# A macaron block on 8 cores: the opening reordered, with weights laid out by 128-column block

## The chip, the cores and the metric

One Trainium2 chip, all 8 of its cores, one launch. The metric is the device time of the slowest core in microseconds, as the median of three runs. The 8 cores run the same program and don't talk to each other: cores 0 to 3 take the first row of the batch and cores 4 to 7 the second, and each core owns a quarter of every 128-token group of its row.

## The reference

The block is feed-forward, attention, feed-forward, each behind a layer norm, on x of shape (2, 1024, 256), all in fp32:

```python
x = x + 0.5 * ffn(layernorm(x), SU_ug, SU_dp, Wscale_ug, Wscale_dp, W_up, W_gate, W_down)
x = x + attention(layernorm(x), Wq, Wk, Wv, Wo)      # 16 heads of 128, causal, ALiBi, clip
x = x + 0.5 * ffn(layernorm(x), ...)                 # the same weights again

def ffn(x, ...):                                     # hidden 256, inner 1024
    x = fwht(x * SU_ug) / 64                         # normalized Walsh-Hadamard transform
    up   = x @ W_up.T   * (Wscale_ug[:1024] * 64)
    gate = x @ W_gate.T * (Wscale_ug[1024:] * 64)
    x = fwht(silu(gate) * up * SU_dp) / 64
    return x @ W_down.T * (Wscale_dp * 64)
```

## The kernel before

Tokens lie on the 128 partitions in 8 tiles of 128; each core computes the first feed-forward part for all 1024 tokens of its row, in two groups of 512 (four tiles each), since attention needs all keys. The rest is done for its own 256 tokens.

**Precision.** Every matrix product is three: each operand is split into a rounded fp32r part, HI, and the remainder, LO, and `mm3` (L69, L70, L71) adds HI x HI, HI x LO and LO x HI. ACT makes the HI copy, and DVE (from PSUM) or POOL (weights, from SBUF) subtracts to get LO. Most stages are such a chain: PE, ACT copy, DVE remainder, PE.

**The order.** `schedule()` writes out one list of steps, and each engine goes through the same list and does its own part of each step, in that order. So an engine that waits in one step holds all its later ones. Semaphores count finished steps.

**The opening, group 0.** SP issues x of group 0 in four transfers of one tile (L774), two chunks of gate and up weights (L771), the down weights (L777), four more chunks, x of group 1 (L780), three attention weights (L766) and the bias table. ACT's queue loads the vectors, the Hadamard table, the identity and the row scales. PE runs four fp32 products on zeros (L993). DVE computes layer norm statistics (L399 to L406), POOL the reciprocal root (L413), DVE applies it (L421). PE turns y (L434), ACT and DVE take it out of PSUM with the signs (`signed`, L443 and L454), PE multiplies by the Hadamard table (L483), ACT and DVE take that out (`y_t`, L491 and L497). This goes in halves of two tiles. ACT splits gate/up weights (`ug_split`, L1096), POOL makes their remainder (L816).

**The down weights** are transformed once: row scale (`dn_scale`, L648), two butterfly stages (`dn_sum`, two operations of half the elements each, L654 and L655), a split (`dn_split`, ACT L1101, DVE and POOL L658), and the Hadamard product over 128 on PE in four folds (`dn_fold`, L1014), each taken out by ACT (L1107) and DVE (L1226) (`fold_out`). Columns 0 to 159 of the scale and the stages are DVE's and columns 160 to 255 are POOL's. The finished tile `w_dn` lies in q_abs0 and is spilled to memory for the second feed-forward part.

**The main loop** of the first feed-forward part runs over 16 blocks n: `up_gate` n (24 products in two PSUM bank pairs, used in turn), ACT silu (L519), DVE product `hid` (L530), ACT HI of hid (L524), DVE LO (L534), and `down` n (24 products of 256 columns). Block n of gate/up waits until DVE has made hid of block n-2, which frees its banks:

```python
        if n >= 2:
            e.wait_ge(self.hid_done, n - 1)
```

`hid_t` has four slots, so four gate/up blocks (LEAD = 4) run ahead of the first down block, and afterwards down n is followed by gate/up n + 4. The turn of group 1 follows gate/up 5, and its Hadamard pass follows gate/up 6. The first down block waits for two folds.

## Time and profile before

| | us |
|---|---|
| median of three runs | 314.29 |
| lowest and highest run | 313.06, 315.01 |
| the profiled execution, slowest core | 312.1 |
| its other cores | 307.9 to 312.0 |
| PE busy in it | 291.5 (93%) |
| DVE, ACT, POOL busy | 187.4, 145.0, 102.8 |

The time is that of the slowest core, so the profiled execution is shown for core 3. A busy PE is one that had products in its pipeline; it isn't a PE at its peak. An idle engine costs only where another waits for it, so the busy shares are read stretch by stretch. In the timeline an idle time stands in brackets with what ended it.

### The profile page before, as it was taken

What the parts mean: (1) busy time and instruction counts of PE and PEld (TensorE: products, weight loads), DVE (VectorE), ACT (ScalarE), POOL (GpSimd) and SP (SyncE); (2) the same over time, 40 slices, a digit from 0 to 9 for tenths busy, and PEclk for the clock granted to TensorE, in tenths of its full rate; (3) what the DMA queues carried; (4) which work ended last, traced back from release to release, by engine and by line L of the source; (5) the groups of instructions that cost most, each with busy time, mean ns of one, the idle gap of its engine ahead of it and who ended that gap; (6) DMA issues with size and microseconds to landing.
All of it is one profiled execution on the core that took longest, in us unless ns stands there. A gap on an engine that the chain in (4) does not pass through costs nothing.

```text
span 312.1 us, 4834 instructions; the slowest of 8 cores (307.9 to 312.1 us)
## 1 busy us (share of the span) xinstructions
PE 291.5 (93%) x1824; PEld 258.8 (83%) x1824; DVE 187.4 (60%) x437; ACT 145.0 (46%) x289; POOL 102.8 (33%) x99
## 2 busy tenths in 40 slices
PE   8494799999999999997999999999999999998996
PEld 3383698888888978987988999889987899886896
DVE  4389786435742775776854648638664586316353
ACT  1353444325443437466743646534665265313442
POOL 1499410006160114637225751104547133001000
PEclk9887999999999999997999999999999999999999
DMA  7991006002320000502102330000266000000001
GB/s 155 240 313 41 3 0 271 1 0 73 81 67 2 0 17 10 124 5 87 51 1 67 106 98 2 1 2 26 75 170 235 2 0 2 2 0 0 2 0 36
DMA packets 14183, 18.48 MB, mean 59 GB/s; under 512 B 1104, under 2 KB 13264, under 8 KB 13904
## 3 DMA queue, kind: packets, MB, share of 16 engines
q1 hardware_dynamic: 13584, 17.83, 18.9%
q10 hardware_dynamic: 576, 0.34, 0.6%
q8 instruction: 15, 0.25, 0.4%
q14 instruction: 8, 0.07, 0.1%
HBM read 15.55 MB, written 2.36 MB: 57 GB/s over the span
## 4 chain that ended last, share of the span: by engine, by line
PE 75%; DVE 14%; ACT 4%; DMA 3%; issue 2%; SPq 1%; POOL 1%; POOLq 0%; DVEq 0%
PE bank L69 23%; PE bank L71 22%; PE bank L70 22%; PE bank L903 5%; DMA raw_ug<-in_ug_t 3%; PE bank L483 2%; DVE ffn_hid_t L534 2%; PE bank L1014 1%; DVE ffn_hid L530 1%; DVE p_t L1289 1%; DVE q_abs L658 1%; ACT ffn_hid_t L524 1%; DVE prob L1276 1%; DVE ln_stats L399 1%; POOL ln_rstd L413 1%
## 5 line engine op out<-in xcount | busy, mean ns | idle before, releaser
L838 POOL TENSOR_TENSOR w_split<-w_raw,w_split 128x512 fp32r<-128x512 f32 x32 | 41.3, 1304 | 47.9 <-ACT w_split L1129 47.9
L844 POOL TENSOR_SCALAR prob<-prob,inv_sum 128x128 f32<-128x128 f32 (+7 forms) x32 | 23.9, 747 | 83.8 <-DVE inv_sum L1372 83.7
L69 PE MATMUL bank<-ffn_y_t,w_ug 128*128 128x512 f32 (+1 forms) x100 | 35.8, 358 | 4.4 <-POOL w_ug L816 4.3
L70 PE MATMUL bank<-ffn_y_t,w_ug 128*128 128x512 f32 (+1 forms) x100 | 35.5, 355 | 0.0
L71 PE MATMUL bank<-ffn_y_t,w_ug 128*128 128x512 f32 (+1 forms) x100 | 35.4, 354 | 0.0
L69 PE MATMUL bank<-keys,q_abs 128*128 128x512 f32 (+3 forms) x96 | 33.4, 348 | 0.9 <-DVE minus_max L1276 0.9
L69 PE MATMUL bank<-p_t,value 128*128 128x512 f32 (+1 forms) x96 | 33.4, 348 | 0.6 <-DVE p_t L1289 0.3
L71 PE MATMUL bank<-p_t,value 128*128 128x512 f32 (+1 forms) x96 | 33.3, 347 | 0.0
L70 PE MATMUL bank<-p_t,value 128*128 128x512 f32 (+1 forms) x96 | 33.2, 346 | 0.0
L71 PE MATMUL bank<-keys,q_abs 128*128 128x512 f32 (+3 forms) x96 | 32.9, 342 | 0.0
L70 PE MATMUL bank<-keys,q_abs 128*128 128x512 f32 (+3 forms) x96 | 32.8, 342 | 0.0
L1160 ACT ACTIVATE p_t<-bank 128x512 fp32r<-128x512 f32 (+3 forms) x48 | 21.7, 491 | 19.2 <-PE bank L903 19.1
L1297 DVE TENSOR_TENSOR mixed<-bank,mixed 128x512 fp32r<-128x512 f32 x16 | 11.0, 690 | 32.6 <-ACT mixed L1168 32.6
L530 DVE SCALAR_TENSOR_TENSOR ffn_hid<-bank,vec,ffn_silu 128x512 f32<-128x512 f32 (+1 forms) x24 | 15.8, 660 | 23.1 <-ACT ffn_silu L519 22.9
L1147 ACT ACTIVATE prob<-prob,minus_max 128x128 f32<-128x128 f32 (+7 forms) x32 | 24.8, 776 | 9.9 <-DVE minus_max L1276 9.8
L1289 DVE TENSOR_TENSOR p_t<-bank,p_t 128x512 fp32r<-128x512 f32 (+3 forms) x48 | 25.0, 551 | 4.3 <-ACT p_t L1160 4.3
L524 ACT ACTIVATE ffn_hid_t<-ffn_hid 128x512 fp32r<-128x512 f32 (+1 forms) x24 | 13.5, 562 | 29.4 <-DVE ffn_hid L530 29.4
L1259 DVE TENSOR_SCALAR bank<-bank 128x512 f32<-128x512 f32 (+3 forms) x48 | 25.8, 554 | 0.9 <-PE bank L71 0.6
L534 DVE TENSOR_TENSOR ffn_hid_t<-ffn_hid,ffn_hid_t 128x512 fp32r<-128x512 f32 (+1 forms) x24 | 16.9, 705 | 15.1 <-ACT ffn_hid_t L524 15.1
L69 PEld LDWEIGHTS bank<-ffn_y_t,w_ug 128*128 128x128 f32 x100 | 19.3, 193 | 7.4 <-POOL w_ug L816 4.8
L519 ACT ACTIVATE ffn_silu<-bank,vec 128x512 f32<-128x512 f32 (+1 forms) x24 | 14.8, 617 | 22.8 <-PE bank L71 22.7
L69 PE MATMUL bank<-q_abs,ffn_hid_t 128*128 128x256 f32 x80 | 23.2, 289 | 0.0
(121 smaller groups left out, 761.4 us busy)
## 6 DMA issues: line engine op xcount, KB each, us to landing
w_raw<-in_wq_t SPq DMA_DIRECT2D x8, 256.0 KB, 3.7
w_raw<-in_wk SPq DMA_DIRECT2D x8, 256.0 KB, 2.9
w_dn_spill<-q_abs SPq DMA_DIRECT2D x1, 2048.0 KB, 6.6
w_raw<-in_wv_t SPq DMA_DIRECT2D x8, 256.0 KB, 3.0
w_raw<-in_wo_t SPq DMA_DIRECT2D x8, 256.0 KB, 2.9
q_abs<-w_dn_spill SPq DMA_DIRECT2D x1, 2048.0 KB, 10.6
raw_ug<-in_ug_t SPq DMA_DIRECT2D x4, 256.0 KB, 10.9
raw_dn<-in_dn_t SPq DMA_DIRECT2D x1, 1024.0 KB, 11.8
```

The lines of the kernel that those rows point to most:

```text
L69: nc.tensor.matmul(out, lhs[HI], rhs[HI], start=start, stop=False, **kw)
L70: nc.tensor.matmul(out, lhs[HI], rhs[LO], start=False, stop=False, **kw)
L71: return nc.tensor.matmul(out, lhs[LO], rhs[HI], start=False, stop=stop, **kw)
L524: nc.scalar.activation(self.hid_t[:, n % 4, HI, :], self.hid[:, n % 2, :], ACT.Copy)\
L530: nc.vector.scalar_tensor_tensor(self.hid[:, n % 2, :], self.up_ps[n % 2][:, 0:self.tokens], self.vec[:, j:j + 1], self.silu[:, n % 2, :], ...
L534: nc.vector.tensor_tensor(self.hid_t[:, n % 4, LO, :], self.hid[:, n % 2, :], self.hid_t[:, n % 4, HI, :].bitcast(F32), ALU.subtract)\
L838: nc.gpsimd.tensor_tensor(split(*a, LO), w_raw[:, n % RAW, :], split(*a, HI).bitcast(F32), ALU.subtract).then_inc(w_lo, 1)
L844: nc.gpsimd.tensor_scalar(row, row, inv_sum[:, u % KT:u % KT + 1], 1.0, ALU.mult, ALU.mult)\
L1147: nc.scalar.activation(row, row, ACT.Exp, scale=-1.0, bias=minus_max[:, g:g + 1], accum_out=row_sum[:, g:g + 1]).then_inc(exp_done, 1)
L1160: nc.scalar.activation(turned_place(u, n, HI), turn_bank(k)[:, 0:cols] .rearrange("p (t q) -> p t q", q=P), ACT.Copy).then_inc(t_hi, 1)
L1259: nc.vector.tensor_scalar(ps, ps, CLIP, -CLIP, ALU.min, ALU.max).then_inc(clip_done, 1)
L1289: nc.vector.tensor_tensor(turned_place(u, n, LO), turn_bank(k)[:, 0:cols] .rearrange("p (t q) -> p t q", q=P), turned_place(u, n, HI).bitc ...
```

## The change

- **Layouts.** The host lays out x, the gate/up weights (by block of 128 columns: gate and up of one block together), the down weights and the attention weights so that each partition's part of a transfer is contiguous. The gate/up chunks are now 1, 1, 2, 2 and 2 blocks, and a block waits for its own chunk only.
- **Loads.** x of group 0 comes in two transfers of two tiles: one first on SP's queue, one first on ACT's, ahead of identity, vectors, Hadamard table and row scales. SP goes on with three chunks, the down weights, two chunks, x of group 1 and the bias. The first three attention weights are issued in a later step (`first_weights`), behind the spill, since their tile's place in SBUF has changed.
- **Order.** On ACT the copies of the turned x (`ln1_turn`, `had1`) stand ahead of most weight splits. The cast of the Hadamard table moves from DVE to ACT, as the first step there; the Hadamard scale moves into the table, and DVE scales only one vector.
- **PE.** Three warm-up products instead of four, and four products of 256 columns (`keep_warm` 6) behind the Hadamard pass.
- **Down weights.** Scale and stages are done by DVE alone, in all 256 columns, and spread between the gate/up blocks.
- **Lead.** Six gate/up blocks ahead of the first down block; hid of blocks 4 to 7 goes into the tile of q_abs1 (`early_hid`), free at that time. Down 0 and 1 are followed by gate/up 6 and 7, down 2 and 3 by none, down 4 by gate/up 8 and so on, as before. The turn of group 1 still follows down 1, its Hadamard pass down 2.

```diff
-UG_CHUNKS = [(INTER, 256), (0, 256), (INTER + 256, 256), (256, 256), (INTER + 512, 512), (512, 512)]
-DN_SPLIT = 160
+UG_CHUNKS = [(0, 1), (1, 1), (2, 2), (4, 2), (6, 2)]
+EARLY_LEAD = 6
-WARM_UP = 4
+WARM_UP = 3
...
     add("warm_up")
-    add("ln1_stats", 0)
-    add("ln1_stats", 1)
+    add("had_cast")
+    for part in (0, 1):
+        add("ln1_stats", part)
+    for part in (0, 1):
+        add("ln1_apply", part)
+    add("ln1_turn", 0)
     add("ug_split", 0)
-    add("ug_split", 1)
-    add("ln1_apply", 0)
-    add("ln1_apply", 1)
-    add("consts")
-    add("ln1_turn", 0)
     add("ln1_turn", 1)
     add("had1", 0)
+    add("ug_split", 1)
     add("had1", 1)
+    add("keep_warm", 6, 4)
+    add("consts")
+    add("ug_split", 2)
     add("dn_scale")
-    add("dn_sum", 4)
-    add("dn_sum", 2)
-    add("ug_split", 2)
-    add("ug_split", 3)
-    add("ug_split", 4)
     add("up_gate", 0, 0)
     add("up_gate", 0, 1)
+    add("dn_sum", 4)
+    add("up_gate", 1)
+    add("ug_split", 3)
+    add("dn_sum", 2)
+    add("up_gate", 2)
     add("dn_split", 0)
     add("dn_split", 1)
-    add("up_gate", 1)
-    add("ug_split", 5)
-    add("fold_out", 0)
-    add("fold_out", 1)
-    add("up_gate", 2)
-    add("dn_fold", 0)
-    add("dn_fold", 1)
     add("up_gate", 3)
-    add("dn_fold", 2)
-    add("dn_fold", 3)
+    add("ug_split", 4)
     for part in (2, 3):
         add("ln1_stats", part)
-    add("fold_out", 2)
-    add("fold_out", 3)
+    add("up_gate", 4)
+    for k in (0, 1):
+        add("dn_fold", k)
+    for k in (0, 1):
+        add("fold_out", k)
+    add("up_gate", 5)
+    for k in (2, 3):
+        add("dn_fold", k)
+    for k in (2, 3):
+        add("fold_out", k)
+    add("first_weights")
     for part in (2, 3):
         add("ln1_apply", part)
...
-        add("up_gate", n + LEAD)
+        if n < 2:
+            add("up_gate", n + EARLY_LEAD)
+        if n >= LEAD:
+            add("up_gate", n + LEAD)
...
+    def hid_place(self, n, w):
+
+        if self.early_hid is not None and 4 <= n < JC:
+            return self.early_hid[:, n - 4, w, :]
+        return self.hid_t[:, n % 4, w, :]
...
-        def dn_scale(engine, cols):
-            rows = ws_rows[:, cols].unsqueeze(1).broadcast_to([P, JC, cols.stop - cols.start])
-            return engine.tensor_tensor(raw_dn[:, :, cols], raw_dn[:, :, cols], rows, ALU.mult)
+        def dn_scale():
+            rows = ws_rows[:, :].unsqueeze(1).broadcast_to([P, JC, D])
+            return nc.vector.tensor_tensor(raw_dn[:, :, :], raw_dn[:, :, :], rows, ALU.mult)
...
-            for t in range(TT):
-                sp.dma_start(xs[:, t, :], x_v[:, t, :]).then_inc(x_tile_in[t], 16)
-            for n in range(2):
+            sp.dma_start(xs[:, 0:2, :], x[:, 0:2]).then_inc(x_in[0], 16)
+            for n in range(3):
                 load_ug(n)
-            sp.dma_start(raw_dn[:, :, :], dn_t.rearrange("(j p) o -> p j o", p=P)).then_inc(dn_in, 16)
-            for n in range(2, len(UG_CHUNKS)):
+            sp.dma_start(raw_dn[:, :, :], dn).then_inc(dn_in, 16)
+            for n in range(3, len(UG_CHUNKS)):
                 load_ug(n)
...
+            act.dma_start(xs[:, 2:4, :], x[:, 2:4]).then_inc(x_in[1], 16)
+            act.dma_start(ident[:, :], c_ident).then_inc(ident_in, 16)
             act.dma_start(vec[:, :], vecs).then_inc(vec_in, 16)
             act.dma_start(raw_had[:, :, :], c_had).then_inc(had_in, 16)
-            act.dma_start(ident[:, :], c_ident).then_inc(ident_in, 16)
             act.dma_start(ws_rows[:, :], ws_dp).then_inc(dn_in, 16)
...
+                if kind == "had_cast":
+                    act.wait_ge(had_in, 16)
+                    nc.scalar.activation(had[:, :, :], raw_had[:, :, :], ACT.Copy).then_inc(had_set, 1)
```

## Rows read from the trace of the kernel before

**Rows 1.** the page: the profiled execution

```profile
span 312.1 us, 4834 instructions; the slowest of 8 cores (307.9 to 312.1 us)
```

**Rows 2.** stretches of 10 us: PE, PEld, DVE, ACT, POOL busy, clock, DMA share, GB/s

```profile
20.00:30.00 10.00, 5.68 (x22) 4.22 (x21) 9.27 (x6) 4.74 (x6) 9.92 (x7) 0.87 0.41 146
...
40.00:50.00 10.00, 10.00 (x64) 8.91 (x63) 8.36 (x24) 4.22 (x9) 1.40 (x2) 1.00 0.31 131
```

**Rows 3.** timeline of PE: start us, us, line, output and inputs, count

```profile
13.74 3.65 PE L483 MATMUL bank<-signed,had 128*128 128x256 f32 x16 [3.87 <-DVE signed L454]
17.20 0.31 PE L69 MATMUL bank<-ffn_y_t,w_ug 128*128 128x256 f32 x1
...
27.35 0.69 PE L69 MATMUL bank<-ffn_y_t,w_ug 128*128 128x512 f32 x1 [4.32 <-POOL w_ug L816]
...
38.36 2.06 PE L1014 MATMUL bank<-q_abs,had 128*128 128x256 f32 x16
40.26 0.28 PE L69 MATMUL bank<-q_abs,ffn_hid_t 128*128 128x256 f32 x1
...
41.70 0.39 PE L69 MATMUL bank<-ffn_y_t,w_ug 128*128 128x512 f32 x1
...
44.47 0.28 PE L69 MATMUL bank<-q_abs,ffn_hid_t 128*128 128x256 f32 x1
...
48.69 1.03 PE L434 MATMUL bank<-ident,y 128*128 128x128 f32 x8
```

**Rows 4.** timeline of PE, further on: start of the sixth down block

```profile
64.05 0.28 PE L69 MATMUL bank<-q_abs,ffn_hid_t 128*128 128x256 f32 x1
```

**Rows 5.** timeline of ACT, same columns

```profile
11.28 1.35 ACT L1096 ACTIVATE w_ug<-raw_ug 128x512 fp32r<-128x512 f32 x2 [7.18 <-DMA raw_ug<-in_ug_t]
12.54 1.56 ACT L443 ACTIVATE signed<-bank,vec 128x256 fp32r<-128x256 f32 x4
...
34.75 1.04 ACT L1096 ACTIVATE w_ug<-raw_ug 128x1024 fp32r<-128x1024 f32 x1
...
44.67 0.69 ACT L519 ACTIVATE ffn_silu<-bank,vec 128x512 f32<-128x512 f32 x1 [1.62 <-PE bank L71]
```

**Rows 6.** timeline of DVE, same columns

```profile
6.60 0.43 DVE L399 BATCH_NORM_STATS2 ln_stats<-xs 128x6 f32<-128x256 f32 x1 [0.15 <-DMA xs<-in_x]
...
18.19 1.53 DVE L648 TENSOR_TENSOR raw_dn<-raw_dn,ws_rows 128x1280 f32<-128x1280 f32 x1
...
27.53 2.67 DVE L534 TENSOR_TENSOR ffn_hid_t<-ffn_hid,ffn_hid_t 128x512 fp32r<-128x512 f32 x1 [0.70 <-ACT ffn_hid_t L524]
30.12 3.39 DVE L658 TENSOR_TENSOR q_abs<-raw_dn,q_abs 128x1024 fp32r<-128x1024 f32 x1
...
42.23 0.74 DVE L399 BATCH_NORM_STATS2 ln_stats<-xs 128x6 f32<-128x256 f32 x2
...
44.51 1.65 DVE L1226 SCALAR_TENSOR_TENSOR q_abs<-bank,vec,q_abs 128x256 fp32r<-128x256 f32 x4
...
47.37 0.75 DVE L530 SCALAR_TENSOR_TENSOR ffn_hid<-bank,vec,ffn_silu 128x512 f32<-128x512 f32 x1
...
51.67 1.40 DVE L454 SCALAR_TENSOR_TENSOR signed<-bank,vec,signed 128x512 fp32r<-128x512 f32 x2
```

**Rows 7.** timeline of POOL, same columns

```profile
29.61 2.82 POOL L658 TENSOR_TENSOR q_abs<-raw_dn,q_abs 128x1024 fp32r<-128x1024 f32 x1
35.87 2.41 POOL L816 TENSOR_TENSOR w_ug<-raw_ug,w_ug 128x1024 fp32r<-128x1024 f32 x1 [3.44 <-ACT w_ug L1096]
```

**Rows 8.** stretches of 2 us, for what the transfers moved; last column GB/s

```profile
4.00:6.00 2.00, 2.00 (x4) 0.80 (x3) 1.00 (x5) 0.10 (x1) 0.06 (x1) 1.00 0.91 227
...
20.00:22.00 2.00, 2.00 (x12) 1.64 (x11) 2.00 (x2) 0.75 (x1) 1.92 (x2) 1.00 1.05 351
```

**Rows 9.** DMA issues: KB each, us from issue to landing

```profile
raw_dn<-in_dn_t SPq DMA_DIRECT2D x1, 1024.0 KB, 11.8
...
raw_had<-in_c_had ACTq DMA_DIRECT2D x1, 128.0 KB, 4.1
```

148 lines of the change are left out of this document (76 added, 72 removed).

## The prediction

> **What bounds the kernel now.** I read the stretches of the span first, then the timelines of the engines in the first 65 us, then the DMA issues. The execution takes 312.1 us on its slowest core [rows 1]. From 40 us on PE is busy 10 us of 10 at full clock; between 20 and 30 us it was busy 5.68, while DVE had 9.27 and POOL 9.92 [rows 2]. So the kernel is bound by PE except in its opening, and there by the vector engines. In the timeline of PE the reader should see three delays [rows 3]: PE is idle 3.87 us before the Hadamard pass at 13.74; that pass then takes 3.5 us (16 products of 256 columns, to 17.20), where the same 16 in the fold of the down weights take 1.9 (38.36 to 40.26), so it ran near half clock (1.2 rather than 2.4 GHz); and PE is idle 4.32 us before the third gate/up block at 27.35. From the first down block at 40.26 nothing is missing. Whatever the change gains must still stand when the schedules meet again: behind gate/up block 8, where the sixth down block starts at 64.05 [rows 4]. After that both kernels issue the same work in the same order.
>
> **Prices.** PE: down block 1.44 us, gate/up block 2.77 (40.26, 41.70, 44.47), two folds 1.9, turn 0.8 [rows 3]. ACT: a split of 1024 elements 1.0, of 512 0.6, four evictions of 256 1.56, silu 0.7 [rows 5]. DVE: hid 0.75; then it waits 0.70 for ACT's rounded copy; the remainder 0.6 when unhindered, since at 47.37 hid, wait and the next instructions follow so; statistics of four tiles 2.3 (42.23 to 44.51); remainders of four fold pieces 1.65 [rows 6]. POOL: remainder of 1024 elements 2.4, so 1.2 for 512 [rows 7].
>
> One price must be read from two rows together. DVE's remainder of 1024 elements starts at 30.12 and takes 3.39, to 33.51; POOL's starts at 29.61 and ends at 32.43 [rows 6, 7]. DVE's 512-element remainder at 27.53 takes 2.67 instead of about 0.6. The two engines' operations with two SBUF inputs do not overlap: DVE stood until POOL was done, then needed 1.08. So 1024 elements cost DVE 1.08, 2048 some 2.2 (the 1280 at 18.19 took 1.53, which fits), plus the rest of any POOL remainder in progress. I take strict alternation, as these rows show.
>
> **The front.** x: its last tile of the first group reached DVE at 6.60 [rows 6]. Now two transfers of two tiles lead two queues. 0.5 MB of x at 227 GB/s (4 to 6 us) is 2.3 us, at 351 (20 to 22 us, larger packets) 1.5 [rows 8]; flow starts near 2.2, so both land at 4.2 to 5.2; I take 4.9, nearer the low rate plus its receipt. Statistics (2.3), POOL's reciprocal root (hidden behind the first apply) and two applies end at 8.8; the first half's turn ends at 8.5. Old ACT then stood in weight splits for which ugs had landed only at 11.28, and began the signed copies at 12.54 [rows 5]; now they start at 8.6, if the Hadamard table is there. That table's cast stands first on ACT, and its load is the fourth on ACT's queue. Before, as second, it had landed about 5.3 (issued 1.2, plus 4.1) [rows 9]. Bounds: 5.3 below; above, 10.0, if 1.8 MB (its own queue's 0.46 and the 1.3 of the four SP transfers ahead in packet count) go at the low rate. I take 8.0, between the rates, which hides the 0.3 us cast.
>
> The Trainium skill, "DMA: Bandwidth & Descriptors", section "Queues, rings and completion order", says that each DMA engine takes turns between queues by packet, not by byte. By that rule the constants, of 128 small packets each, wait for as many packets of SP's larger ones, which gives the 10.0 end of this bound rather than 5.3. It speaks against putting x ahead of them; no row of before shows a table behind such packets.
>
> From 8.6 the chain is old work with one 512-element split (0.6) after each half: half 0 copied by 10.0, half 1 by 10.8, Hadamard copies of half 0 on ACT 10.8 to 11.6, DVE's remainders to 12.3, split, copies of half 1 to 12.95, remainders to 13.5. The first block starts at 12.4, against 17.20. The clock: PE has gaps of at most 1.5 us here, so I price full clock; at half clock it is 1 us more. The three warm-up products end near 6.3 and the four new ones fill PE 0.5 us behind the Hadamard pass, beside DVE's copies: both cost nothing, or that 0.5.
>
> **The middle, where DVE decides.** DVE now does all columns of the down scaling and sums: 2.2 plus twice 2 x 1.1, 6.6 us, where POOL used to take 3/8.
> - Scale 13.6 to 15.8, if the down weights have landed by then. Before they landed at 15.4 (3.6 plus 11.8) [rows 9]; ahead of or with them are 3.0 MB now, which from 2.2 us gives 10.8 at 351 GB/s and 15.4 at 227. I take before 14.0, the packets being large; POOL's remainder of chunk 2 (copied by ACT at 13.95) then stands until 15.8 and ends 18.1.
> - PE: blocks 0 and 1 to 18.0, block 2 18.2 to 21.0.
> - DVE: hid 0 to 16.75, remainder behind POOL to 18.75, first sum to 20.9, hid 1 to 21.65. Block 3 needs that bank: 21.7 to 24.5.
> - Remainder 1 to 23.0, second sum's first half to 24.1, POOL's chunk 3 to 26.4, the other half to 27.5, hid 2 to 28.2. Block 4 waits for it: PE idle 3.8, a new stall of the size of the old one. Behind it the clock falls as before; with some 1.6 us for that, block 4 ends 32.7, folds and block 5 39.3.
> - Remainder 2 to 29.5, ACT's two down copies to 30.75, DVE's to 30.95, POOL's to 33.25, hid 3 to 32.15, remainder 3 behind POOL to 33.9, statistics of group 1 to 36.2, hid 4 36.9, remainder 4 38.2, the first four fold remainders (at 0.41) to 40.0.
> So the first down block starts at 40.05 instead of 40.26, but with blocks 4 and 5 behind it: 5.5 + 0.2 = 5.75 us ahead.
>
> **Given back.** The turn of group 1 used to be followed by down 2 and block 6 before its Hadamard pass; now by down 2 alone. After block 7 ends at 48.5 (down 0, block 6, down 1, block 7), turn and down 2 fill PE until 50.75. Before, from 48.69 to the second signed remainder (51.67 plus 1.40) were 4.4 us [rows 3, 6]; the same delay behind 48.5 lets PE end the pass at 54.3 rather than 52.6. Lost: 1.7. Two downs and block 8 follow: 60.0 against 64.05. Gain 4.05.
>
> **At nothing.** The later spill, the weight loads behind it (used some 10 us later) and contiguous weight rows: PE runs at 10 of 10 beside them. If the loads came in late, each would cost its own 3 us once. The Hadamard scaling moves into the table. Casts and constants move 0.3 us from DVE to ACT, counted above.
>
> The sum against the execution: 312.1 - 4.05 = 308.05. The median of the runs shown, 314.29, is 2.2 above that execution, so I forecast 310.2.
>
> **Rivals.**
> 1. The down weights land after 14.0. POOL's chunk 2 goes first, DVE scales 16.3 to 18.5, and all that follows on DVE is 1.75 later: 312.0. Spoken for by the 15.4 of before; against by the larger packets. Chance 0.21.
> 2. The constants are late, the packet rule above: table at 10.0, signed copies 10.4 instead of 8.6, front and DVE 1.8 later: 312.0. Chance 0.13. The rule of the two queues in "Trainium Kernel Development and Optimization", "Key Constraints" (they share the engines, only issue time is saved), points the same way; the rows of before show one queue carrying x only.
> 3. DVE isn't held by POOL: the three waits (0.65, 2.3, 0.45) fall away, and with them the stall before block 4: 3.4 more, 306.8. For it: only if splits land elsewhere in time than I lay them; against: the two rows at 30 us. Chance 0.19.
> 4. Slower: the stall before block 4 leaves the clock at half not for some 3 us but until the folds are done. Blocks 4, 5 and the folds, 9.3 us, take 18.6 from 28.3, to 46.9, 6.9 past 40.0: 317.1. It erases the gain from 13 us of half clock on. Against it: after the stall at 27.35 PE was at full clock before 40 us [rows 2, 3]. Chance 0.07.
> 5. The forecast, 309.0 to 311.1: 0.40.
>
> About 1% (3.1 us) is what a measurement of this kernel tells from no change. Faster by more: forecast, rival 3 and a little less for its margin of 1 us, 0.57; within 1%: rivals 1 and 2, 0.33; slower: 0.10. The range 306.0 to 313.3 leaves out rival 4 and the edges.
>
> **What would show it.** Right: first block near 12.4; block 4 waiting on bank release by DVE's hid for 3 to 4 us near 24 to 28; first down near 40; PE idle 1.7 us before the third Hadamard pass; no other new wait later. Wrong: a first block after 14 (rival 2); DVE's scale over 4 us long or starting past 14 (rival 1); down 0 before 38 (rival 3); many products at half clock past 33 (rival 4).

## The result, and the profile after

| | before | after |
|---|---|---|
| median, in the runs that compare the two | 314.65 us | 318.65 us |
| time after as a ratio of before, with its interval | | 1.0157 (1.0111 to 1.0203) |
| the profiled execution, slowest core | 312.1 us (core 3) | 317.6 us (core 2) |
| its other cores | 307.9 to 312.0 us | 312.1 to 316.4 us |

The changed kernel is slower, by 1.6%, where 310.2 us was forecast. The ratios leave out executions in a slower state of the chip, such as one of 341.24 us that the median before of 314.65 counts. All ratios below are against the kernel before in the same series of runs, whose medians there were 313.3 to 314.2 us.

I read the changed kernel in the same order as the old one. First where the two meet again: the prediction named the start of the sixth down block, behind which both issue the same work. For each core (0 to 7), in us from the span's start:

```
            core   0     1     2     3     4     5     6     7
before, it starts 64.0  61.2  64.2  64.0  63.9  64.0  64.1  63.0
after, it starts  68.7  66.3  71.1  65.6  68.8  69.8  68.8  68.2
before, the rest 248.0 246.7 246.9 248.1 246.9 246.8 246.8 246.7
after, the rest  246.6 246.8 246.5 246.5 246.6 246.6 246.8 246.9
```

What follows that point lasts 246.5 to 248.1 us on every core of both. So all that the change did is in the opening, and on core 2 it has lost some 7 us there. Next the page of the changed kernel, then the stretches of 2 us of core 2 (as in [rows 8]: busy times of PE, PEld, DVE, ACT, POOL, then the clock, the DMA share and GB/s in the last column).

```profile
span 317.6 us, 4824 instructions; the slowest of 8 cores (312.1 to 317.6 us)
```

```profile
2.00:4.00 2.00, 2.00 (x3) 0.67 (x2) 0.00 (x0) 0.00 (x0) 0.00 (x0) 1.00 0.69 90
4.00:6.00 2.00, 2.00 (x4) 0.67 (x2) 0.00 (x0) 0.20 (x1) 0.00 (x0) 1.00 0.99 147
6.00:8.00 2.00, 0.82 (x2) 0.00 (x0) 1.25 (x6) 1.28 (x2) 0.00 (x0) 1.00 0.75 110
8.00:10.00 2.00, 0.00 (x0) 0.00 (x0) 1.66 (x8) 0.00 (x0) 1.50 (x2) 1.00 0.76 98
...
12.00:14.00 2.00, 1.84 (x8) 1.44 (x8) 0.00 (x0) 0.00 (x0) 0.00 (x0) 0.50 1.05 424
```

Before, 227 GB/s flowed from 4 to 6 us [rows 8]; now 147, and 98 to 110 in the next four us, with the DMA engines busy 75 to 99% of the time. From 12 to 14 us it is 424. Core 3 of the same execution, the fastest, had 304 and 279 between 4 and 8 us: four cores were below 145 GB/s over those 4 us, the other four at 196 to 292. The 227 of before is core 3's, and the highest there: its seven other cores moved 90 to 170 GB/s from 4 to 6 us, and all eight 180 to 216 over 4 to 8 us. Here its core 4:

```profile
4.00:6.00 2.00, 2.00 (x4) 0.80 (x3) 0.63 (x4) 0.11 (x1) 0.71 (x1) 1.00 0.43 90
```

The DMA issues of the changed kernel's core 2 (KB, and us from issue to landing, which answer to [rows 9]) and ACT's timeline say who paid:

```profile
xs<-in_x ACTq DMA_DIRECT2D x1, 256.0 KB, 7.0
...
raw_had<-in_c_had ACTq DMA_DIRECT2D x1, 128.0 KB, 13.8
ws_rows<-in_ws_dp ACTq DMA_DIRECT2D x1, 128.0 KB, 16.4
ident<-in_c_ident ACTq DMA_DIRECT2D x1, 64.0 KB, 10.7
...
raw_dn<-in_dn SPq DMA_DIRECT2D x1, 1024.0 KB, 13.7
```

```profile
15.98 0.42 ACT L1194 ACTIVATE had<-raw_had 128x256 fp32r<-128x256 f32 x1 [8.69 <-DMA raw_had<-in_c_had]
16.30 0.82 ACT L451 ACTIVATE signed<-bank,vec 128x256 fp32r<-128x256 f32 x2
```

The Hadamard table needs 13.8 us, against 4.1 [rows 9]. ACT's first step, its cast, waits for it to 15.98, and everything is queued behind that cast: the signed copies begin at 16.30, where the old kernel had them at 12.54 [rows 5]. Two more timelines show what became of the rest. PE, against [rows 3] and [rows 4]:

```profile
11.87 1.97 PE L442 MATMUL bank<-ident,y 128*128 128x128 f32 x8 [5.05 <-DMA ident<-in_c_ident]
17.51 3.75 PE L504 MATMUL bank<-signed,had 128*128 128x256 f32 x16 [3.66 <-DVE signed L462]
...
21.91 0.41 PE L70 MATMUL bank<-ffn_y_t,w_ug 128*128 128x256 f32 x1
...
38.15 0.77 PE L70 MATMUL bank<-ffn_y_t,w_ug 128*128 128x512 f32 x1 [3.51 <-DVE ffn_hid L550]
...
50.96 0.39 PE L70 MATMUL bank<-q_abs,ffn_hid_t 128*128 128x256 f32 x1 [0.51 <-DVE q_abs L1244]
...
63.27 2.31 PE L504 MATMUL bank<-signed,had 128*128 128x512 f32 x8 [1.32 <-DVE signed L462]
```

and DVE with, in the second fence, POOL, against [rows 6] and [rows 7]:

```profile
33.96 3.38 DVE L677 TENSOR_TENSOR raw_dn<-sum_dn 128x1024 f32<-128x1024 f32 x1
37.27 0.74 DVE L550 SCALAR_TENSOR_TENSOR ffn_hid<-bank,vec,ffn_silu 128x512 f32<-128x512 f32 x1
...
43.59 0.74 DVE L407 BATCH_NORM_STATS2 ln_stats<-xs 128x6 f32<-128x256 f32 x2
...
44.65 1.38 DVE L414 TENSOR_SCALAR ln_var<-ln_mean_var 128x2 f32<-128x2 f32 x1
...
47.08 0.74 DVE L550 SCALAR_TENSOR_TENSOR ffn_hid<-bank,vec,ffn_silu 128x512 f32<-128x512 f32 x1
```

```profile
33.21 3.05 POOL L834 TENSOR_TENSOR w_ug<-raw_ug,w_ug 128x1024 fp32r<-128x1024 f32 x1 [6.56 <-ACT w_ug L1114]
...
43.62 2.39 POOL L834 TENSOR_TENSOR w_ug<-raw_ug,w_ug 128x1024 fp32r<-128x1024 f32 x1 [0.50 <-ACT w_ug L1114]
```

PE's line reads: turn at 11.87 (waiting for the identity, which landed 10.7 us after its issue), Hadamard pass at 17.51 at half clock, first block 21.91, a stall of 3.51 us before block 4 at 38.15, first down block at 50.96, and an idle 1.32 before the third Hadamard pass. DVE's line has two instructions that are longer than their work: the last sum at 33.96 (3.38; the same operation on the first pair of stages, at 29.64, took 1.22) stands until POOL's remainder of 33.21 is done at 36.26, and the variance at 44.65, 2 elements per partition, takes 1.38 where 0.17 is usual, until POOL's remainder of 43.62 is done at 46.01.

### The profile page after: what moved, and what is told of

It is laid out like the page before. It is cut to its first block, busy times and chain, and to the rows that moved or that the text cites. A ratio compares the mean times of both kernels' runs of the same rounds, so it can differ in the third digit from the quotient of the medians.

```text
span 317.6 us, 4824 instructions; the slowest of 8 cores (312.1 to 317.6 us)
## 1 busy us (share of the span) xinstructions
PE 293.3 (92%) x1826; PEld 260.1 (82%) x1826; DVE 185.7 (58%) x435; ACT 144.6 (46%) x289; POOL 95.5 (30%) x93
## 2 busy tenths in 40 slices
DMA packets 7607, 18.48 MB, mean 58 GB/s; under 512 B 1056, under 2 KB 1952, under 8 KB 7200
## 4 chain that ended last, share of the span: by engine, by line
PE 71%; DVE 15%; ACT 6%; DMA 4%; issue 2%; POOL 1%; ACTq 0%; POOLq 0%; DVEq 0%
PE bank L70 22%; PE bank L72 21%; PE bank L71 21%; PE bank L915 5%; DMA raw_had<-in_c_had 4%; DVE ffn_hid L550 2%; PE bank L504 2%; ACT ffn_hid_t L544 2%; DVE ffn_hid_t L554 2%; DVE ln_stats L407 1%; DVE p_t L1307 1%; DVE raw_dn L677 1%; ACT ffn_silu L539 1%; DVE prob L1294 1%; DVE ln_var L414 1%
## 5 line engine op out<-in xcount | busy, mean ns | idle before, releaser
L70 PE MATMUL bank<-ffn_y_t,w_ug 128*128 128x512 f32 (+1 forms) x100 | 36.6, 366 | 3.9 <-DVE ffn_hid L550 3.8
L71 PE MATMUL bank<-ffn_y_t,w_ug 128*128 128x512 f32 (+1 forms) x100 | 36.2, 362 | 0.0
L72 PE MATMUL bank<-ffn_y_t,w_ug 128*128 128x512 f32 (+1 forms) x100 | 36.2, 362 | 0.0
L915 PE MATMUL bank<-ident,prob 128*128 128x128 f32 x144 | 21.1, 274 | 1.6 <-DVE p_t L1307 1.4
L1149 ACT ACTIVATE w_split<-w_raw 128x512 fp32r<-128x512 f32 x32 | 19.1, 625 | 6.9 <-PE bank L72 3.3
L1188 ACT ACTIVATE mixed<-bank 128x512 fp32r<-128x512 f32 x16 | 9.6, 598 | 27.8 <-PE bank L72 27.8
## 6 DMA issues: line engine op xcount, KB each, us to landing
raw_ug<-in_ug SPq DMA_DIRECT2D x3, 512.0 KB, 13.8
raw_dn<-in_dn SPq DMA_DIRECT2D x1, 1024.0 KB, 13.7
```

The costliest lines, as they stand in the source:

```text
L70: nc.tensor.matmul(out, lhs[HI], rhs[HI], start=start, stop=False, **kw)
L71: nc.tensor.matmul(out, lhs[HI], rhs[LO], start=False, stop=False, **kw)
L72: return nc.tensor.matmul(out, lhs[LO], rhs[HI], start=False, stop=stop, **kw)
L915: last = nc.tensor.transpose(turn_bank(k)[:, i * P:(i + 1) * P], prob[:, u % PROBS, t * P:(t + 1) * P], ident[:, :])
L1149: nc.scalar.activation(split(kind, pair, HI), w_raw[:, n % RAW, :], ACT.Copy).then_inc(w_hi, 1)
```

## Experiments

**Two suspects for the late table.** In the changed kernel the table is behind x on ACT's queue, and the new layouts cut the rows of x and gate/up, 2 or 4 KB for each partition, out of longer rows: 8 KB from one partition's row of x to the next, 16 KB for gate/up. I call that distance the pitch. Before, it was 1 KB for x (rows side by side) and 8 KB for gate/up, with rows of 1 or 2 KB. Four kernels take these apart. The first two change ACT's or SP's queue in the changed kernel.

*Constants ahead of x on ACT's queue* (`e1_consts_first`):

```diff
-            act.dma_start(xs[:, 2:4, :], x[:, 2:4]).then_inc(x_in[1], 16)
             act.dma_start(ident[:, :], c_ident).then_inc(ident_in, 16)
             act.dma_start(vec[:, :], vecs).then_inc(vec_in, 16)
             act.dma_start(raw_had[:, :, :], c_had).then_inc(had_in, 16)
+            act.dma_start(xs[:, 2:4, :], x[:, 2:4]).then_inc(x_in[1], 16)
```

> The changed kernel with one thing moved: on ACT's queue the identity, the vectors and the Hadamard table are issued ahead of x[2:4] instead of behind it. Theory A (the place behind x on the queue made the constants late): the table lands before 9 us, the signed copies start at 9 to 10 us instead of 15.0 to 16.3, the first gate/up block near 13.5, and the time falls from 318.6 to 309 to 312. Theory B (a slow start of all transfers, whatever their place): the second pair of x tiles is late instead, the first block starts at 15 or later, and the time stays above 314.

Measured: 321.45 us, ratio 1.0258 (1.0213 to 1.0303), slower than the change itself. DMA issues of core 2:

```profile
xs<-in_x ACTq DMA_DIRECT2D x1, 256.0 KB, 14.1
...
raw_had<-in_c_had ACTq DMA_DIRECT2D x1, 128.0 KB, 11.7
```

The table is cast at 8.8 to 13.3 us instead of 11.3 to 16.0, but now x is late: its second pair needs 14.1 us from its issue (10.3 to 14.1 over the cores), and the signed copies start at 15.2 to 19.0. So what stands behind on ACT's queue comes late. But the table itself, with no x ahead of it, still took 7.1 to 11.7 us from its issue, against 2.8 to 4.4 before: its place behind x isn't the whole cause, which speaks against theory A.

*The second pair of x on SP's queue, behind the first; ACT's queue carries vectors, table, identity, scales* (`e2_x_on_sp`):

```diff
             sp.dma_start(xs[:, 0:2, :], x[:, 0:2]).then_inc(x_in[0], 16)
+            sp.dma_start(xs[:, 2:4, :], x[:, 2:4]).then_inc(x_in[1], 16)
...
-            act.dma_start(xs[:, 2:4, :], x[:, 2:4]).then_inc(x_in[1], 16)
-            act.dma_start(ident[:, :], c_ident).then_inc(ident_in, 16)
             act.dma_start(vec[:, :], vecs).then_inc(vec_in, 16)
             act.dma_start(raw_had[:, :, :], c_had).then_inc(had_in, 16)
+            act.dma_start(ident[:, :], c_ident).then_inc(ident_in, 16)
```

> The changed kernel with x[2:4] back on SP's queue behind x[0:2], and ACT's queue as before (vectors, table, identity, row scales). Theory A: like the run with the constants first, within 1 us, since the table again has nothing ahead of it: 309 to 312. If sharing by packet also counts, the row scales, last on ACT's queue beside SP's 2 to 8 KB packets, still land later than the 7.4 us of before, perhaps at 10 to 14, and DVE's down scaling starts with them. Theory B: x late and a first block at 15 or later, above 314.

Measured: 316.06 us, ratio 1.0110 (1.0048 to 1.0172); theory A's 309 to 312 didn't come. The table is cast at 7.8 to 10.3 us. But four cores (1, 2, 5, 6) move only 82 to 97 GB/s between 4 and 8 us, and there x lands at 8.8 to 9.9; the sixth down block starts at 63.3 on the best core and at 70.2 on the worst. Stretches of core 6:

```profile
4.00:6.00 2.00, 2.00 (x4) 0.67 (x2) 1.17 (x5) 0.12 (x1) 0.00 (x0) 1.00 0.88 60
6.00:8.00 2.00, 0.28 (x1) 0.00 (x0) 0.00 (x0) 0.00 (x0) 0.71 (x1) 1.00 0.95 104
```

So the place in the queue is one part, and a slow flow in the first 8 us is another, which this edit leaves.

The other two start from the kernel before and add one thing of the change each.

*Old layouts, x tiles 2 and 3 first on ACT's queue, ahead of the constants* (`e3_old_x_on_act`):

```diff
-            for t in range(TT):
+            for t in range(2):
                 sp.dma_start(xs[:, t, :], x_v[:, t, :]).then_inc(x_tile_in[t], 16)
...
+            for t in range(2, TT):
+                act.dma_start(xs[:, t, :], x_act[:, t, :]).then_inc(x_tile_in[t], 16)
+            act.dma_start(ident[:, :], c_ident).then_inc(ident_in, 16)
             act.dma_start(vec[:, :], vecs).then_inc(vec_in, 16)
             act.dma_start(raw_had[:, :, :], c_had).then_inc(had_in, 16)
-            act.dma_start(ident[:, :], c_ident).then_inc(ident_in, 16)
```

> The kernel before with one part of the change alone: x tiles 2 and 3 are issued first on ACT's queue, ahead of identity, vectors and table; all transfers keep their 1 KB packets and their order of work. Theory A (place alone): the table lands several us later than its 5.3, but the old order needs it only at 12.5, so at most 0.5% slower, 314 to 316. If large packets are what starves ACT's queue, the table lands before 8 here.

Measured: 314.17 us, ratio 1.0025 (1.0003 to 1.0048). The DMA issues of core 6:

```profile
xs<-in_x ACTq DMA_DIRECT2D x2, 128.0 KB, 2.9
...
raw_had<-in_c_had ACTq DMA_DIRECT2D x1, 128.0 KB, 10.2
```

x is fast (2.8 to 3.8 us on the cores), the table needs 8.9 to 10.2 us instead of 2.8 to 4.4. So the place behind x and the identity costs the table some 6 us with no new layout in play. It hardly costs time here, because the old ACT stood in weight splits until 12.54 anyway [rows 5]: the old order hid what the new one lays open.

*Old order, only the contiguous layouts* (`e4_old_contig`):

```diff
-            ug_v = ug_t.rearrange("(c p) n -> p c n", p=P)
-            x_v = x.rearrange("(t p) d -> p t d", p=P)
+            x_v = x
...
-                sp.dma_start(raw_ug[n][:, :, :], ug_v[:, :, first:first + cols]).then_inc(ug_in[n], 16)
+                at = DC * sum(c for _, c in UG_CHUNKS[:n])
+                sp.dma_start(raw_ug[n][:, :, :].rearrange("p c n -> p (c n)"), ug_t[:, at:at + DC * cols])\
+                    .then_inc(ug_in[n], 16)
...
-            sp.dma_start(raw_dn[:, :, :], dn_t.rearrange("(j p) o -> p j o", p=P)).then_inc(dn_in, 16)
+            sp.dma_start(raw_dn[:, :, :], dn_t).then_inc(dn_in, 16)
```

> The kernel before with the layouts alone: x, gate/up, down and attention weights contiguous for each partition, packets of 2 to 8 KB, all queues and the order of work as before. Theory B (the layout makes the transfers start slowly): under 160 GB/s on several cores in the first 8 us, x and the first weights later than the 6.6 and 11.3 us of before, time 315 to 318. Theory A: the transfers are at least as fast as before, the table lands at 5 to 8 us, time 312 to 314.5.

Measured: 315.57 us, ratio 1.0091 (1.0056 to 1.0125). The layouts cost time by themselves, which is theory B. On core 5 the last tile of x is read at 10.60 us (before, 6.60 on core 3 [rows 6]). Its stretches:

```profile
4.00:6.00 2.00, 2.00 (x4) 0.81 (x3) 0.43 (x1) 0.10 (x1) 0.00 (x0) 1.00 0.56 117
6.00:8.00 2.00, 1.54 (x4) 0.40 (x2) 0.42 (x3) 0.00 (x0) 0.71 (x1) 1.00 0.82 89
```

**Pitch or packet size?** The new layouts changed two things together: the packets grew from 1 KB to 2 KB and more (of a whole execution's 14183 packets 13264 were under 2 KB, now 1952 of 7607), and the pitch grew, for x from 1 to 8 KB and for gate/up from 8 to 16 KB. Two kernels take these apart, in the changed kernel: the first takes away the pitch and keeps the packets, the second takes away both. In `e5_blocks` x and gate/up are stored so that each transfer is one contiguous block; packets and queues stay:

```diff
-            sp.dma_start(xs[:, 0:2, :], x[:, 0:2]).then_inc(x_in[0], 16)
+            sp.dma_start(xs[:, 0:2, :], x_part(0, 2)).then_inc(x_in[0], 16)
...
-                sp.dma_start(raw_ug[n][:, :, :, :, :], ug[:, first:first + js]).then_inc(ug_in[n], 16)
+                sp.dma_start(raw_ug[n][:, :, :, :, :].rearrange("p j k c n -> p (j k c n)"),
+                             ug[first * P:(first + js) * P, :].rearrange("(p j) m -> p (j m)", p=P))\
+                    .then_inc(ug_in[n], 16)
...
+        def x_part(a, b):
+            return x[a * P:b * P, :].rearrange("(p t) d -> p t d", p=P)
```

> The changed kernel, its queues and packet sizes as they are (2 and 4 KB), but x and each gate/up chunk stored as one contiguous block per transfer: rows of neighbouring partitions lie 2 or 4 KB apart instead of 8 KB (x) and 16 KB (gate/up). Theory P (the wide row pitch makes the first 8 us slow, 40 to 140 GB/s on the slower cores): the first 8 us reach 180 GB/s or more on all cores, the table lands 3 to 5 us earlier, time 311 to 315. Theory S (large packets themselves are slow or starve ACT's queue): the slow start and the time stay, 317 to 320.

In `e6_small` x, gate/up and down weights are planes of 1 KB rows side by side, so packets are 1 KB as in the old kernel. The old gate/up rows weren't side by side, so the pitch of 1 KB "as before the change" in its expectation holds for x and the down weights only:

```diff
+        x_v = x.rearrange("(t p) d -> p t d", p=P)
...
-                sp.dma_start(raw_ug[n][:, :, :, :, :], ug[:, first:first + js]).then_inc(ug_in[n], 16)
+                sp.dma_start(raw_ug[n][:, :, :, :, :].rearrange("p j k c n -> p (j k) (c n)"),
+                             ug[2 * first * P:2 * (first + js) * P, :].rearrange("(m p) n -> p m n", p=P))\
+                    .then_inc(ug_in[n], 16)
...
-            sp.dma_start(raw_dn[:, :, :], dn).then_inc(dn_in, 16)
+            sp.dma_start(raw_dn[:, :, :], dn.rearrange("(j p) o -> p j o", p=P)).then_inc(dn_in, 16)
```

> The changed kernel with its queues and order, but x, gate/up and down weights in DRAM as planes of 128 rows of 1 KB, so 1 KB packets at 1 KB pitch, as before the change. Theory S: table lands 10 to 11 us after the start as with x first on ACT's queue in the old kernel, first gate/up block near 14, time 310 to 313. Theory P: the same as the run with contiguous blocks, within 1 us.

Measured: `e5_blocks` 317.68 us, ratio 1.0131 (1.0078 to 1.0185); `e6_small` 316.55 us, ratio 1.0089 (1.0060 to 1.0118). Stretches and the table's issue of `e5_blocks`, core 3:

```profile
4.00:6.00 2.00, 2.00 (x4) 0.58 (x2) 0.17 (x1) 0.69 (x2) 0.00 (x0) 1.00 0.81 228
6.00:8.00 2.00, 0.10 (x1) 0.00 (x0) 1.90 (x9) 0.00 (x0) 0.71 (x1) 1.00 0.89 276
```

```profile
raw_had<-in_c_had ACTq DMA_DIRECT2D x1, 128.0 KB, 10.5
```

With blocks, x is there at 3.9 to 5.8 us, and every core moves 210 to 264 GB/s between 4 and 8 us: the slow flow is gone, with the packets of the changed kernel. So the pitch made the slow flow. The time hardly shows it: 1.0131 can't be told from the change's 1.0157, and the 311 to 315 us that were expected with a fast start didn't come. The table still needs 9.7 to 12.0 us from its issue, and the cast comes at 11.9 to 14.1. With 1 KB packets it needs 6.7 to 11.4: less than in `e5_blocks` on five cores, more on three. So the packets' size may have a part in the table's wait, but a smaller one than its place in the queue; this isn't settled here.

*Only x in blocks* (`e14_x_blocks`, the `x_part` lines above alone):

```diff
-            act.dma_start(xs[:, 2:4, :], x[:, 2:4]).then_inc(x_in[1], 16)
+            act.dma_start(xs[:, 2:4, :], x_part(2, 4)).then_inc(x_in[1], 16)
```

> The changed kernel with x alone stored as one contiguous block per transfer; the gate/up weights keep rows 16 KB apart. If the pitch of x alone makes the slow start: x on all cores at 4 to 6 us, the first 8 us above 150 GB/s, as with all in blocks (317.7). If the weights' pitch does it: x early on most cores, but still 80 to 130 GB/s from 4 to 8 us on some, the table at 14 to 16 there, 318 to 319.

Measured: 318.63 us, ratio 1.0157 (1.0123 to 1.0192), the changed kernel's own. x is early (3.8 to 6.0 us), but once it is in, the flow of gate/up weights with their pitch of 16 KB falls, on core 2 from 305 GB/s (2 to 4 us) to

```profile
4.00:6.00 2.00, 2.00 (x4) 0.67 (x2) 1.90 (x9) 0.59 (x2) 0.70 (x1) 1.00 0.82 80
6.00:8.00 2.00, 0.93 (x2) 0.00 (x0) 1.63 (x7) 0.00 (x0) 0.80 (x2) 1.00 0.91 161
```

and the table is cast at 11.6 to 13.9, earlier than the 14 to 16 expected for this case. Three cores (2, 4, 6) moved 120 to 159 GB/s between 4 and 8 us, fewer than any core with all in blocks. So both layouts matter: x's for when x lands, gate/up's for the flow behind it.

**Both parts cured.** `e7_small_x_on_sp` and `e8_blocks_x_on_sp` are `e6_small` and `e5_blocks` with the queues of `e2_x_on_sp` (its diff on top of theirs).

```diff
-            sp.dma_start(xs[:, 0:2, :], x[:, 0:2]).then_inc(x_in[0], 16)
+            sp.dma_start(xs[:, 0:2, :], x_part(0, 2)).then_inc(x_in[0], 16)
+            sp.dma_start(xs[:, 2:4, :], x_part(2, 4)).then_inc(x_in[1], 16)
...
-            act.dma_start(xs[:, 2:4, :], x[:, 2:4]).then_inc(x_in[1], 16)
```

> 1 KB planes as in the last run, and x[2:4] on SP's queue with vectors, table and identity first on ACT's. If both the packets and the place on the queue made the constants late, this is the opening that was forecast: table at 5 to 6 us, signed copies at 8.6 to 9.5, first block at 12.5 to 13.5, time 308 to 311 (ratio 0.98 to 0.99). If the new order of work itself is what costs, 314 or more in spite of early constants.

> Contiguous blocks per transfer (2 to 8 KB packets at equal pitch) and x[2:4] on SP's queue with the constants first on ACT's. Theory P: as the run with 1 KB planes and the same queues, 308 to 311. Theory S: slower than it by 2 us or more, near the 316.1 of the run with the constants first and the changed layouts.

Measured: 315.07 us, ratio 1.0040 (1.0015 to 1.0064), and 314.12 us, ratio 0.9991 (0.9967 to 1.0016). The table of `e8_blocks_x_on_sp` is cast at 4.9 to 7.3 us, the signed copies begin at 7.8 to 9.8 (forecast 8.6), the first block at 11.6 to 15.1 (forecast 12.4), DVE's scale at 14.0 to 15.3 (forecast 13.6). With small packets the scale starts at 14.5 to 17.0, which may be why that variant is behind; the two intervals just touch. Both are above the 308 to 311 expected. The two cures together are worth 1.7% against the changed kernel, where the blocks alone brought nothing clear of noise (1.0131) and the queue alone some 0.5% (1.0110). And with the front about as forecast the change is worth nothing: 314.12 is still 3.9 us above the forecast.

Over all kernels the flow divides by layout. In the nine kernels with x and gate/up side by side (`e5_blocks` to `e13_warm4_pass_late`) no core of the profiled execution was below 180 GB/s between 4 and 8 us; in the five with the new layouts (the change, `e1_consts_first`, `e2_x_on_sp`, `e4_old_contig`, `e15_after_stats_late`) the slowest core had 82 to 141. With the old layouts it had 180 (before) and 152 (`e3_old_x_on_act`).

PE's timeline of the slowest core of `e8_blocks_x_on_sp`, 5, and its stretch behind the first down block:

```profile
8.74 2.03 PE L442 MATMUL bank<-ident,y 128*128 128x128 f32 x8 [2.78 <-DVE y L429]
10.72 3.75 PE L504 MATMUL bank<-signed,had 128*128 128x256 f32 x16
...
30.58 0.47 PE L70 MATMUL bank<-ffn_y_t,w_ug 128*128 128x512 f32 x1 [3.53 <-DVE ffn_hid L550]
...
43.41 0.58 PE L70 MATMUL bank<-q_abs,ffn_hid_t 128*128 128x256 f32 x1 [3.18 <-DVE q_abs L1249]
```

```profile
44.00:46.00 2.00, 2.00 (x11) 2.00 (x11) 1.27 (x4) 1.95 (x5) 0.00 (x0) 0.50 0.00 0
```

Two things stand against the forecast. The Hadamard pass ran at half clock, 3.75 us for 16 products, behind an idle of 2.78 us before the turn. And PE waits 3.18 us for the fold's remainders before the first down block, after which it is granted half clock: down 0 and block 6 take 6.92 us (43.41 to 50.33) instead of the 4.2 of [rows 3], 2.7 more. The other seven cores waited 1.6 to 1.9 us there.

*The front's clock* (`e9_warm4`, `e8_blocks_x_on_sp` with four warm-up products instead of three):

```diff
-WARM_UP = 3
+WARM_UP = 4
```

> The version with contiguous blocks and x on SP's queue (314.1 us; its clock falls to half near 9 us and the first Hadamard pass takes 3.75 us) with four warm-up products instead of three. If the missing product lets the clock fall: full clock at least until 11 us on most cores, the pass in 2 to 3 us, first gate/up block 1 us earlier, 0.5 to 1.5 us faster. If the gaps between the turn and the pass decide, the pass stays at 3.7 us and the time within 0.3%.

Measured: 313.68 us, ratio 1.0001 (0.9985 to 1.0017). All cores have full clock from 8 to 16 us, and the first block starts at 12.0 to 13.3 instead of 11.6 to 15.1. It brings nothing, since DVE decides: the first down block starts at 41.4 to 43.4, where it was 41.8 to 43.4, and on core 4, the slowest, PE still waits 3.21 us before it:

```profile
10.48 2.28 PE L504 MATMUL bank<-signed,had 128*128 128x256 f32 x16 [0.16 <-DVE signed L462]
...
43.21 0.58 PE L70 MATMUL bank<-q_abs,ffn_hid_t 128*128 128x256 f32 x1 [3.21 <-DVE q_abs L1249]
```

*DVE's order* (`e10_stats_late`, `e8_blocks_x_on_sp` with the statistics of group 1 behind the first folds):

```diff
-    for part in (2, 3):
-        add("ln1_stats", part)
     add("up_gate", 4)
...
         add("fold_out", k)
+    for part in (2, 3):
+        add("ln1_stats", part)
     add("up_gate", 5)
```

> The same version with the statistics of x group 1 (3.5 us of DVE there, one of them held by POOL's last weight remainder) moved behind the first two folds' evictions. If DVE's chain decides when the first down block starts: down 0 at 39 to 40 instead of 42.5 to 43.4, PE without the 3 us wait and the half clock behind it, 2.5 to 4.5 us faster, 309.5 to 312. If PE's wait only moves to the turn of group 1, within 1 us.

Measured: 311.42 us, ratio 0.9935 (0.9912 to 0.9957), 2.7 us below `e8_blocks_x_on_sp` by the medians, 1.8 by the ratios. PE has no wait at the first down block, which starts at 40.2 to 41.5 instead of 41.8 to 43.4, and the sixth at 60.2 to 61.5 instead of 62.5 to 66.1. The variance takes 0.17 again, as no POOL remainder runs beside it:

```profile
40.41 0.74 DVE L407 BATCH_NORM_STATS2 ln_stats<-xs 128x6 f32<-128x256 f32 x2
41.18 0.25 DVE L411 BATCH_NORM_AGGREGATE ln_mean_var<-ln_stats 128x2 f32<-128x6 f32 x2
41.46 0.17 DVE L414 TENSOR_SCALAR ln_var<-ln_mean_var 128x2 f32<-128x2 f32 x1
```

**Two parts of the change alone, against `e8_blocks_x_on_sp`.** `e11_pool_share` gives the columns from 160 on of the down scaling and sums back to POOL, as before the change:

```diff
+DN_SPLIT = 160
...
-                    dn_scale().then_inc(dn_summed, 1)
+                    dn_scale(nc.vector, dve_cols).then_inc(dve_summed, 1)
...
+                elif kind == "dn_scale":
+                    pool.wait_ge(dn_in, 32)
+                    dn_scale(nc.gpsimd, pool_cols).then_inc(pool_summed, 1)
+                elif kind == "dn_sum":
+                    pool.wait_ge(pool_summed, 1 + DN_STAGES.index(a[0]))
+                    dn_sum(nc.gpsimd, a[0], pool_cols).then_inc(pool_summed, 1)
```

> The same version with one part of the change undone: scale and stages of the down weights shared again, columns 160 to 255 on POOL. If DVE and POOL simply take turns for operations with two SBUF inputs, DVE saves 2.4 us of its own and waits for about as much of POOL's: within 1 us of 314.1. If the concentration on DVE is what made it late: 2 us faster.

`e12_lead4` takes the lead back to four blocks:

```diff
-    add("up_gate", 4)
...
-    add("up_gate", 5)
...
-        if n < 2:
-            add("up_gate", n + EARLY_LEAD)
-        if n >= LEAD:
-            add("up_gate", n + LEAD)
+        add("up_gate", n + LEAD)
```

> The same version with four gate/up blocks ahead of the first down block instead of six; blocks 4 and 5 come back between the down blocks. My account credits the six with 5.5 us, less 1.7 us of wait at the third Hadamard pass: with four, down 0 moves up only as far as DVE allows (its hid and remainder of block 4, 1.4 us plus the wait, leave the chain), to 39 to 40.5, and the time is 1 to 3 us slower than 314.1. If DVE's chain alone decides and PE's lead is worth nothing, it is within 0.5 us.

Measured: 315.66 us, ratio 1.0059 (1.0040 to 1.0078), and 315.28 us, ratio 1.0058 (1.0035 to 1.0082). So giving POOL its share back is neither the "within 1 us" nor the "2 us faster" of the expectation: to have the sums on DVE alone is worth 2.1 us by the ratios. The lead is worth 1.2 by the medians (2.1 by the ratios), within the 1 to 3 expected. Without the lead PE's longest wait is the first fold's, for the down weights' remainders:

```profile
PE bank L1032 <- DVE q_abs L678: 6.3, 1, 6.3
```

Six blocks ahead cover that wait of 6.3 us. But only 1 or 2 of it are won, since PE then waits at other places of DVE's chain.

**A version that beats both.** `e13_warm4_pass_late` is `e10_stats_late` with four warm-up products and the Hadamard pass of group 1 behind down 3 instead of down 2:

```diff
-        if n == 2:
+        if n == 3:
             add("had1", 2)
```

> The fastest version so far (contiguous blocks, x on SP's queue, statistics of group 1 behind the first folds' evictions, 311.4 us) with four warm-up products and the third Hadamard pass one down block later, behind down 3. If the 1.3 us wait at that pass is a real loss: PE doesn't wait there, at most 0.8 us at block 8 instead, and the sixth down block starts at 59 to 60 instead of 60.2 to 61.5: 310 to 311. If the wait only moves to block 8: 311.4 within 0.3%.

Measured: 309.97 us, ratio 0.9889 (0.9864 to 0.9914). The third pass starts without a wait on every core, here core 2:

```profile
9.98 2.28 PE L504 MATMUL bank<-signed,had 128*128 128x256 f32 x16 [0.67 <-DVE signed L462]
...
53.10 2.32 PE L504 MATMUL bank<-signed,had 128*128 128x512 f32 x8
```

The sixth down block starts at 58.4 to 61.5. From the first to the sixth it is 18.8 to 18.9 us on every core, where `e10_stats_late` has 20.0: that 1.1 us is the later pass. What the fourth warm-up product adds beside it was not measured by itself.

*The late statistics alone, in the changed kernel* (`e15_after_stats_late`, the diff of `e10_stats_late`):

> The changed kernel, late constants and all, with only the statistics of x group 1 moved behind the first two folds' evictions. If the late front and the DVE chain add up: the same gain of 2.5 us as in the version with early constants, 315.5 to 316.5. If the slack behind a late front hides the chain: 318.6 within 0.5 us.

Measured: 318.84 us, ratio 1.0167 (1.0130 to 1.0204), no gain. The sixth down block starts earlier (66.1 to 69.6, after: 65.6 to 71.1), but the rest takes 247.9 to 248.3 us on every core, against 246.5 to 246.9 in the changed kernel. Such a longer rest goes with a stretch below full clock between 130 and 160 us. Of the 136 cores in the profiled executions of all 17 kernels, 34 have a rest of 247.6 us or more, and each of these has such a stretch; the others, at 247.3 or less, have none. Cores 0 and 3 of the kernel before are two of the 34. Two cores of one execution of `e10_stats_late` show it; core 1, rest 246.7, and core 4, rest 248.0:

```profile
140.00:150.00 10.00, 10.00 (x80) 9.59 (x79) 8.08 (x22) 7.85 (x18) 5.48 (x6) 1.00 0.26 79
```

```profile
140.00:150.00 10.00, 9.35 (x64) 9.20 (x64) 6.57 (x18) 7.27 (x16) 5.24 (x6) 0.83 0.39 106
```

At a mean of 0.83 the clock was at half for a third of the 10 us, which costs PE up to 1.7 us. That this is what took back the gain of `e15_after_stats_late` fits the numbers (its slowest core had 0.95 and 0.88 from 140 to 160 us) but no kernel was built to show it, and why some cores fall into it is open. So the time is the one expected if a late front hides DVE's chain, but that isn't shown to be its reason.

## Why the prediction was wrong, point by point

**The front is the step that failed first**, and in it one term: the table, "I take 8.0", with an upper bound of 10.0. It landed at 11.3 to 16.0. By the medians this and the late transfers with it are 4.5 us (318.65 to the 314.12 of `e8_blocks_x_on_sp`) of the 8.4 that the forecast was off; the other 3.9 are in the middle, below. Rival 2 had the mechanism (constants behind x, queues that share the engines) and was priced at 1.8 us; on core 2 it was 7.7. Its price was wrong for two reasons. First, x put ahead on ACT's queue delays the table by some 6 us with the old layouts already (`e3_old_x_on_act`), so 8.0 would have needed a much better flow than the old kernel's, where `e3_old_x_on_act` had it at 11.5 to 12.8. Second, the rate. The "low rate" of the bound, 227 GB/s, was the highest of the eight cores in that stretch. At the 180 to 216 GB/s that they had over 4 to 8 us, the bound's 1.8 MB land at some 10.5 to 12.2 (an estimate from those rates), about what `e3_old_x_on_act` showed. And the change widened the pitch, with 147 and 110 GB/s between 4 and 8 us on core 2. I had listed "contiguous weight rows" under what costs nothing. `e4_old_contig` measured it at +0.9%. Each partition's part was contiguous, but the rows of x, which had been side by side, no longer were, and those of gate/up lay twice as far apart. x itself, taken at 4.9, was read from 5.8 to 7.6 us on, late too, but hidden behind the table.

**The packet rule.** With packets of 1 KB on both queues the table was 8.9 to 10.2 us on its way in the old kernel (`e3_old_x_on_act`) and 6.7 to 11.4 in `e6_small`; with packets of 2 KB and more in `e5_blocks` 9.7 to 12.0. The Trainium skill, "DMA: Bandwidth & Descriptors", "Queues, rings and completion order", lets each DMA engine take turns between queues by packet, and counts some 9 to 17 descriptors to a packet, so that its packets need not be the profile's. Five cores of eight agree with the rule in direction, three don't, so these runs don't bear it out. Of the pitch, the Trainium skill, "DMA: Bandwidth & Descriptors", "Latency and other measured facts", has copies of rows of 16 KiB at 207 GB/s for a row pitch of 512 KiB and 103 at 4 MiB; here pitches of 8 and 16 KB, with rows of 2 and 4 KB, already went with 107 to 292 GB/s between 4 and 8 us, where blocks had 210 to 264.

**Rival 1**, down weights too late, did not decide, though its condition was met: issued at 2.8 and 13.7 us on their way, the down weights landed at 16.5, past 14.0, and the row scales at 19.2. But DVE was free only at 22.12, and by then both were in. With the front cured it tells on the three cores whose first block starts earliest: in `e8_blocks_x_on_sp` DVE waits there 0.7 to 1.4 us for the down weights, starts its scale at 14.0 to 14.1 and then takes 3.4 to 4.0 us for it instead of 2.3, since POOL's remainder came first. So the head start of these cores over the others is lost again.

**The clock in the front** was priced at full with 1 us at stake. It was at half from 10 to 23.6 us on core 2, in the pass (3.75 us) and in part of the first block. `e9_warm4` restores it and gains nothing in time, since DVE's chain ends last; in the changed kernel it is part of the next term.

**The middle.** The order of waits was right. DVE is held by POOL at the second sum, as priced; hid 2 came 10.8 us after hid 0, forecast 11.5; block 4 waited 3.51, forecast 3.8; half clock followed for some 6 us of PE's work (block 4 at 38.15 to 43.41, 5.3 us instead of 2.8, a cost of 2.5 where 1.6 was set in), and ended some 0.7 us into the first folds, so rival 4's long half clock didn't come. Rival 3 was false: the two lines at 33.96 and 33.21 show DVE held. The Trainium skill, "SBUF — State Buffer", "Who interferes with whom", has this: an operation of VectorE with two SBUF inputs against one of GpSimd that reads SBUF, and the trace agrees (3.38 instead of 1.22). What the working missed is the statistics, 2.3 us in it and 3.5 measured: a remainder of POOL runs beside them, that of the last weight chunk, for which the working has no line, and the variance waits for its end. The forecast also had PE idle only 0.75 us before the first down block; in `e8_blocks_x_on_sp` it was 3.18, with half clock behind it. `e10_stats_late` takes the statistics out of the way: between the slowest cores of the two the sixth down block comes 4.6 us earlier (66.1 to 61.5), 1.9 of it at the first down block (43.4 to 41.5) and 2.7 by the clock behind it. The longer rest (246.6 and 248.0) took 1.4 of that back.

**Lead and give-back.** The third Hadamard pass waits 1.32, forecast 1.7, and moving it is part of the gain of `e13_warm4_pass_late`. Taking back the lead costs 1.2 to 2.1 us. From the first to the sixth down block the forecast had 19.95 us, and core 2 took 20.1.

The account of core 2, from the forecast's 60.0 for the sixth down block to 71.1:

| | us |
|---|---|
| signed copies at 16.30 instead of 8.6: the table | 7.7 |
| from there to the end of hid 0 (10.9 us, forecast 8.15): half clock in pass and first block | 2.8 |
| from there to the end of the remainder of hid 3 (16.4 us, forecast 17.15) | -0.8 |
| statistics 3.5 instead of 2.3 | 1.2 |
| from there to the sixth down block (24.0 us from 47.1, forecast 23.8 from 36.2) | 0.2 |
| sum | 11.1 |

The span then came out at 317.6, not at 308.05 + 11.1 = 319.15, because the rest of core 2 took 246.5 us where core 3 of before, on which the sum was made, took 248.1: it is one of the cores with half clock between 130 and 160 us, of which the forecast took no account.

So 3.9 us of the loss against the forecast remained without any late transfer, in DVE's order and the clock: the cured `e8_blocks_x_on_sp` stands at 314.12. Only with the statistics moved, the warm-up longer and the third pass later does the time come to what was forecast (309.97 against 310.2), and by other terms than mine. The kernel before was 313.33 in that series, though, so the gain is 1.1% where the forecast had 1.3.
